# State-space layer: y added to x by an accumulating DMA, and a second group of states multiplied by C on GpSimd in 4 of 16 steps

**Profiler page.** One profiled execution on the slowest core, in us unless ns is written; L12 is line 12 of the kernel. 1 busy time (PEld: TensorE's weight loads), 2 busy tenths in 40 slices (PEclk: granted clock), 3 DMA queues, 4 the chain that ended last, 5 costly groups with the idle time before them and its releaser, 6 DMA issues.

```text
span 3829.1 us, 58209 instructions; the slowest of 8 cores (3814.9 to 3829.1 us)
## 1 busy us (share of the span) xinstructions
PE 3420.5 (89%) x17412; PEld 2259.7 (59%) x17412; DVE 2818.8 (74%) x3217; ACT 2177.5 (57%) x4062; POOL 1951.5 (51%) x1577
## 2 busy tenths in 40 slices
PE   6888888888878778888769999999997999999998
PEld 5777777777777677777664444444443444444443
DVE  4978999999998799999997777777775433433432
ACT  5878778788787787888875777777530000000000
POOL 4878989989898798998980222222210000000000
PEclk9787899989999899899989999999998999999999
DMA  6767575465654654656446887889647756655651
GB/s 207 234 196 227 167 220 171 162 220 176 211 175 151 220 169 176 210 165 231 154 176 219 258 259 261 277 278 289 226 142 216 184 136 164 159 144 151 160 160 50
DMA packets 336055, 741.78 MB, mean 194 GB/s; under 512 B 187264, under 2 KB 196096, under 8 KB 291200
## 3 DMA queue, kind: packets, MB, share of 16 engines
q1 hardware_dynamic: 314448, 645.52, 55.2%
q0 software_dynamic: 20912, 92.28, 7.3%
q10 hardware_dynamic: 384, 0.26, 0.0%
HBM read 577.28 MB, written 118.75 MB: 182 GB/s over the span
## 4 chain that ended last, share of the span: by engine, by line
PE 54%; DVE 21%; issue 10%; ACT 8%; DMA 3%; POOL 2%; DVEq 1%; ACTq 0%; SPq 0%; POOLq 0%
PE pb L1519 23%; PE pb L1500 22%; DVE pb L1068 11%; PE pb L1426 5%; DVE hcb L1084 5%; ACT pb L723 4%; DVE hcb L1068 2%; PE pb L1442 2%; PE pb L1408 2%; POOL ub L1292 1%; ACT wsl L654 1%; DMA wsl<-w1t 1%; DMA xq2t<-xq 1%; DVE bnst L999 1%; DVE dtb L1052 1%
## 5 line engine op out<-in xcount | busy, mean ns | idle before, releaser
L1292 POOL TENSOR_TENSOR ub<-dxt,bbf 128x1024 f32<-128x1024 f32 x512 | 1203.9, 2362 | 60.9 <-DMA bbf<-bc_s 38.3
L1426 PE MATMUL pb<-xlt,wxt 128*128 128x256 f32 x4096 | 978.5, 397 | 88.5 <-DVE dtb L1052 87.2
L1068 DVE TENSOR_TENSOR_SCAN pb<-pb,ub 128x1024 f32<-128x1024 f32 x384 | 880.3, 2292 | 111.4 <-ACT pb L723 81.9
L723 ACT ACTIVATE pb<-dtb,appT 128x255 f32<-128x255 f32 x2048 | 846.7, 460 | 203.0 <-DVE pb L1068 116.4
L1426 PEld LDWEIGHTS pb<-xlt,wxt 128*128 128x128 f32 x4096 | 799.4, 199 | 218.5 <-issue 107.8
L1500 PE MATMUL pb<-w1s,xq1t 128*128 128x512 fp8e4 x4096 | 892.9, 381 | 20.8 <-DVE hb L1198 20.8
L1519 PE MATMUL pb<-w2s,xq2t 128*128 128x512 fp8e4 x4096 | 884.2, 379 | 0.0
L1442 PE MATMUL pb<-identT,hcb 128*128 128x128 f32 x4096 | 580.6, 305 | 264.1 <-DVE hcb L1084 229.0
L1442 PEld LDWEIGHTS pb<-identT,hcb 128*128 128x128 f32 x4096 | 541.3, 160 | 306.8 <-issue 304.6
L1500 PEld LDWEIGHTS pb<-w1s,xq1t 128*128 128x128 bf16 x4096 | 402.1, 98 | 511.2 <-issue 33.8
L1519 PEld LDWEIGHTS pb<-w2s,xq2t 128*128 128x128 bf16 x4096 | 400.8, 98 | 483.3
(11 more groups left out here) (104 smaller groups left out, 2669.6 us busy)
## 6 DMA issues: line engine op xcount, KB each, us to landing
wxt<-wxpt SPq DMA_DIRECT2D x128, 1024.0 KB, 9.2
wsl<-w1t SPq DMA_DIRECT2D x72, 1024.0 KB, 7.4
wsl<-w2t SPq DMA_DIRECT2D x64, 1024.0 KB, 6.7
gp<-w2t SPq DMA_DIRECT2D x128, 512.0 KB, 5.8
g_s<-gb SPq DMA_DIRECT2D x256, 256.0 KB, 3.7
gp<-g_s SPq DMA_DIRECT2D x128, 512.0 KB, 4.9
w1r<-w1t POOLq DMA_DIRECT2D x112, 512.0 KB, 5.8
tok<-x SPq DMA_DIRECT2D x32, 1024.0 KB, 10.4
```

The costliest lines, as they stand in the source:

```text
L723: e.activation(out=a_ps[g % 2][:, n * TC + 1:(n + 1) * TC], in_=dtb[k % 3][:, 1:TC], func=AF.Exp, scale=app[:, dh * NST + s:dh * NST + s + ...
L1068: e.tensor_tensor_scan(out=out, data0=a_ps[g % 2], data1=ub[:, u:u + 4 * TC], initial=0.0, op0=ALU.mult, op1=ALU.add).then_inc(s_sc, 1)
L1292: e.tensor_mul(ub[:, at_:at_ + 4 * TC].rearrange("p (n t) -> p n t", n=4), dxt[k % 2].unsqueeze(1).to_broadcast([128, 4, TC]), bbf[:, j * ...
L1426: mm = e.matmul(x_ps, wxt[k % 2][:, dc * 128:(dc + 1) * 128], xlt[c % 2][:, dc * TC:(dc + 1) * TC], start=(dc == 0), stop=(dc == ND - 1))
```

**Starting point.**

| what | value |
|---|---|
| median of 3 runs | 3835.09 us (3832.68 to 4034.2) |
| profiled execution | 3830.64 us, span 3829.1 us |
| 60 to 2040 us, busy: VectorE (DVE) | 1810.82 us |
| the same: GpSimd (POOL) | 1728.45 us |
| the same: TensorE (PE) | 1631.54 us |
| the same: ScalarE (ACT) | 1573.88 us |
| granted TensorE clock there | 0.91 |
| 1 MB load of x (`tok<-x`), issue to landing | 10.4 us (median) |
| GpSimd additions of 128x512 | 15.1 us in all, 12 of them |

**Task.**

```python
# x: (8, 2048, 2048) float32, one sample per core
def ssm(x):                      # 16 states per channel
    x_proj = einsum('bld,ed->ble', x, W_xproj)
    dt, B, C = softplus(x_proj[..., :2048]), x_proj[..., 2048:2064], x_proj[..., 2064:]
    A = -exp(A_log)
    # over time t:
    h = exp(dt_t[..., None] * A) * h + dt_t[..., None] * B_t[:, None, :] * x_t[..., None]
    y_t = einsum('bdn,bn->bd', h, C_t) + D * x_t
x = x + layernorm(ssm(layernorm(x)))
x = x + layernorm(ffn(layernorm(x)))   # ffn: two layers with quantised input and weights, gelu between
```

**Change tried.** GpSimd no longer adds y to x for the first 7 chunks. It issues one or two DMAs a tile that read `ybf` and accumulate into `tok`, with a semaphore for each `tok` buffer that counts by 16; the last chunk stays on VectorE with its own semaphore. In steps 4, 7, 8 and 12 of each chunk, group 1 too is scanned into SBUF, and GpSimd copies its carry and multiplies it by C. The waits count the two engines' products by tables.

```diff
-YP = 8
-PG = 0
-DG = [j for j in range(4) if j != PG]
+PG2 = (4, 7, 8, 12)
+PGS = [(0, 1) if k % ND in PG2 else (0,) for k in range(NK)]
...
+    def c_done(e, k):
+        e.wait_ge(s_hc, hc_done[k + 1])
+        e.wait_ge(s_mp, mp_done[k + 1])
...
+    def r1_ready(e, tb):
+        if tb < NTB - 2:
+            e.wait_ge(s_r1[tb % 2], 16 * r1_done[tb % 2][tb // 2 + 1])
+        else:
+            e.wait_ge(s_r1v, sum(len(yruns(NCH - 1)) for _ in range(tb % 2 + 1)))
...
-    def y_add(e, p, tt, pieces):
+    def y_ready(e, p, tt):
         e.wait_ge(s_yn, yn_done[2 * p + tt + 1])
         e.wait_ge(s_tl[tt], 16 * min(2 * p + 3, 2 * NCH))
-        for b, d, n in pieces:
+
+    def pool_y_add(e, p, tt):
+        y_ready(e, p, tt)
+        for b, d, n in yruns(p):
+            at_ = tt * YR * 128 + b * 128
+            e.dma_start(out=tok[tt][:, d * 128:(d + n) * 128],
+                        in_=ybf[:, at_:at_ + n * 128],
+                        accum_op=ALU.add).then_inc(s_r1[tt], 16)
...
         def scan(k, j):
...
-            if j == PG:
+            if j in PGS[k]:
                 out = hcb[:, g % HR * 4 * TC:(g % HR + 1) * 4 * TC]
                 if g >= HR:
                     e.wait_ge(s_ys, (g - HR) // 4 + 1)
             else:
                 out = h_ps
-                if 3 * k + DG.index(j):
-                    e.wait_ge(s_hc, 3 * k + DG.index(j))
+                if c_count(k, j) >= 2:
+                    e.wait_ge(s_hc, c_count(k, j) - 1)
...
-                    if j != PG:
+                    if j not in PGS[k]:
                         carry(k, j)
                         times_c(k, j)
...
             if c >= 1 and dh in (2, 3):
-                y_add(e, c - 1, dh - 2, ypieces(c - 1)[:1])
-            pool_carry(e, k, PG)
-            pool_times_c(e, k, PG)
+                pool_y_add(e, c - 1, dh - 2)
+            for j in PGS[k]:
+                pool_carry(e, k, j)
+                pool_times_c(e, k, j)
             if k + 1 < NK:
                 pool_u(e, k + 1, 2)
                 pool_u(e, k + 1, 3)
                 pool_fix(e, k + 1, 1)
-            if c >= 1 and dh in (2, 3):
-                y_add(e, c - 1, dh - 2, ypieces(c - 1)[1:])
...
     def pe_ysum(e, k):
-        e.wait_ge(s_hc, 3 * (k + 1))
-        e.wait_ge(s_mp, k + 1)
+        c_done(e, k)
```

More of the change, by code:

```diff
@@ L265, in build_nc @@
     s_ye = sem("y_ev")
-    s_r1 = sem("r1_out")
+    s_r1 = [sem(f"r1_added{i}") for i in range(2)]
+    s_r1v = sem("r1_out")
     s_rst = [sem(f"r1_st{i}") for i in range(2)]
@@ L333, in yruns, with c_count @@
         return [(b, 0, n)] + ([(0, n, ND - n)] if n < ND else [])
-    def ypieces(p):
-        return [(b + i, d + i, min(YP, n - i)) for b, d, n in yruns(p) for i in range(0, n, YP)]
+    hc_done = [0]
+    mp_done = [0]
+    for k in range(NK):
+        hc_done.append(hc_done[-1] + 4 - len(PGS[k]))
+        mp_done.append(mp_done[-1] + len(PGS[k]))
+    def c_done(e, k):
+        e.wait_ge(s_hc, hc_done[k + 1])
+        e.wait_ge(s_mp, mp_done[k + 1])
+    def c_count(k, j):
+        if j in PGS[k]:
+            return mp_done[k] + PGS[k].index(j) + 1
+        return hc_done[k] + sum(i not in PGS[k] for i in range(j + 1))
     yn_done = [0]
-    r1_done = [0]
+    r1_done = [[0], [0]]
     for tb in range(NTB):
         yn_done.append(yn_done[-1] + len(yruns(tb // 2)))
-        r1_done.append(r1_done[-1] + len(ypieces(tb // 2)))
+    for p in range(NCH - 1):
+        for tt in range(2):
+            r1_done[tt].append(r1_done[tt][-1] + len(yruns(p)))
+    def r1_ready(e, tb):
[3 more added lines that the diff above has]
+            e.wait_ge(s_r1v, sum(len(yruns(NCH - 1)) for _ in range(tb % 2 + 1)))
     def misc_bank(i):
@@ L413, in sp_c_load @@
     def sp_c_load(e, c, g):
[L414 to L417, removed]
+        if c >= 1 and g not in PGS[c * ND - 1]:
+            e.wait_ge(s_hc, c_count(c * ND - 1, g))
+        if c >= 1:
+            k = max(i for i in range(c * ND) if g in PGS[i]) if g < 2 else -1
+            if k >= 0:
+                e.wait_ge(s_mp, c_count(k, g))
         e.dma_start(out=cbf[:, g * 1024:(g + 1) * 1024],
@@ L422, in sp_r1_store @@
     def sp_r1_store(e, tb):
-        e.wait_ge(s_r1, r1_done[tb + 1])
+        r1_ready(e, tb)
         e.dma_start(out=r1_h[tb, :, :], in_=tok[tb % 2]).then_inc(s_rst[tb % 2], 16)
@@ L428, in sp_q_transpose @@
         if tb >= NTB - 2:
-            e.wait_ge(s_hc, 3 * NK)
-            e.wait_ge(s_mp, NK)
+            e.wait_ge(s_hc, hc_done[NK])
+            e.wait_ge(s_mp, mp_done[NK])
             dst = xq1t[:, tb * D:(tb + 1) * D]
@@ L451, in sp_ssm @@
         sp_wxt(e, 2)
-        for g in DG + [PG]:
+        for g in (1, 2, 3, 0):
             sp_c_load(e, 0, g)
@@ L491, in sp_ssm @@
                 sp_b_loads(e, c + 1, 2, 4)
-                for g in ([1, 0, 2, 3] if PG == 0 else range(4)):
+                for g in (1, 0, 2, 3):
                     sp_c_load(e, c + 1, g)
@@ L694, in act_y @@
         if k >= YR:
-            e.wait_ge(s_r1, r1_done[2 * ((k - YR) // ND + 1)])
+            r1_ready(e, 2 * ((k - YR) // ND))
+            r1_ready(e, 2 * ((k - YR) // ND) + 1)
         b = k % YR
@@ L741, in act_dxx, with dve_y_add @@
                      func=AF.Identity, scale=dpp[:, dh:dh + 1]).then_inc(s_dxx, 1)
-    def y_add(e, p, tt, pieces):
+    def y_ready(e, p, tt):
         e.wait_ge(s_yn, yn_done[2 * p + tt + 1])
         e.wait_ge(s_tl[tt], 16 * min(2 * p + 3, 2 * NCH))
-        for b, d, n in pieces:
+    def pool_y_add(e, p, tt):
[5 more added lines that the diff above has]
+                        accum_op=ALU.add).then_inc(s_r1[tt], 16)
+    def dve_y_add(e, p, tt):
+        y_ready(e, p, tt)
+        for b, d, n in yruns(p):
             at_ = tt * YR * 128 + b * 128
             t = tok[tt][:, d * 128:(d + n) * 128]
-            e.tensor_add(t, ybf[:, at_:at_ + n * 128], t).then_inc(s_r1, 1)
+            e.tensor_add(t, ybf[:, at_:at_ + n * 128], t).then_inc(s_r1v, 1)
     def act_ssm(e):
@@ L1027, in r_absmax @@
         def r_absmax(p, tt):
-            e.wait_ge(s_r1, r1_done[2 * p + tt + 1])
+            r1_ready(e, 2 * p + tt)
             ch.mark(e.tensor_reduce(amr[:, tt:tt + 1], tok[tt], AX.X, ALU.max,
@@ L1124, in ssm @@
             for tt in range(2):
-                y_add(e, p, tt, ypieces(p))
+                dve_y_add(e, p, tt)
             put(e.tensor_scalar(out=dq1[:, 0:NTB - 2], in0=dq1[:, 0:NTB - 2],
@@ L1303, in pool_q @@
         if c >= 1:
-            e.wait_ge(s_hs, 3 * (k - ND + 1))
-            e.wait_ge(s_hp, k - ND + 1)
+            e.wait_ge(s_hs, hc_done[k - ND + 1])
+            e.wait_ge(s_hp, mp_done[k - ND + 1])
         e.tensor_mul(qt[:, at_:at_ + NST], a0t[:, at_:at_ + NST],
@@ L1330, in pool_times_c @@
             e.wait_ge(s_cl[j], 16 * (c + 1))
-        e.wait_ge(s_hp, k + 1)
+        e.wait_ge(s_hp, c_count(k, j))
         h = hcb[:, at_:at_ + 4 * TC]
```

**Forecast.** VectorE was taken to bound the state-space stage, busy 1810.8 of 1980 us. Of 44 us moved off it, 33 remain without step 12, taken as about 30, giving 3806 us, between 3780 and 3840.

**Effect.** The kernel needs nearly the same time, 0.48% less.

The changed kernel takes 3814.55 us (median of 7 runs, 3810.05 to 4115.59), the kernel before 3835.09 us; the ratio is 0.9952, 95% interval 0.9938 to 0.9967. So it is faster, by 20.5 us between the medians (18 us by the ratio), where a gain of 29 had been forecast. Disturbed runs are left out of every ratio here.

What follows compares the result with a forecast made beforehand.

Steps and rivals of the forecast that it cites:

- 44 us is the ceiling: State-space stage: VectorE loses a product (1.22 us) and carry copy (0.155) in 4 steps of 8 chunks, at most 44 us.
- Step 12 may keep nothing: Last third of a chunk: VectorE already waits 29.0 us for ScalarE, so step 12's saving may vanish, leaving 33 us.
- GpSimd's lead in the ring of u: Steps 4, 7, 8: GpSimd needs about 16.4 us against VectorE's 15 to 16; its lead should mostly cover this.
- TensorE's sum over the states will wait for the second product: TensorE's sum waits for GpSimd's later second product, with little effect, as its projections run steps ahead; no size given.
- Taking the additions off GpSimd gives little by itself: GpSimd loses 52 and 15 us of additions, for little gain: VectorE waited 1.0 us a chunk for its fix of u.
- An accumulating DMA of 1 MB may need 15 to 20 us: Between first addition and ScalarE's square, 13.7 us free: a slower DMA stalls 5 us, 14 times, 70 us lost, 3875 us.

**Why the prediction was right in its range and wrong in some of its reasons.**

The prediction was 3806 us, within 3780 to 3840, a gain of some 29 us; 3814.55 us and 20.5 us were measured. The main cause of the outcome: of the 44 us of VectorE's work that were moved, 38 can reach the time, and GpSimd's doing the work costs about 20 of them. With GpSimd's second product cut to 16 of 1024 columns, VectorE's work unchanged, the kernel took 0.990 of the time before (0.9879 to 0.9922); with the whole product it takes 0.9952 (0.9938 to 0.9967). The difference, 20 us, is known to about 10 us either way.

- **VectorE paces the stage, and 44 us is the ceiling.** Right. VectorE's busy time fell by 39.6 us, and with GpSimd's load taken away 38 us reached the time.
- **Step 12 may keep nothing, as VectorE waits for ScalarE there, so 33 us are left.** Wrong step. Step 12 gave 6.8 us over the 8 chunks, and 8.8 with GpSimd's product cut short. VectorE's waits for the decays, the factors of its scans that ScalarE writes, did grow, from 86.6 to 103.2 us, but ScalarE had not become the limit: with the product cut short they were 89.1 us, and with the whole product in every chunk but the last 85.7. What made them 103.2 in the profiled execution of the changed kernel isn't shown.
- **GpSimd's lead in the ring of u, the inputs that it prepares for VectorE's scans, should mostly cover its 16.4 us a step against VectorE's 15 to 16.** The term that was mis-sized: I left 3 us of loss, and it was about 20. What was overlooked is the last chunk. VectorE has no statistics of a next chunk to take there in steps 7 and 8, which took 13.6 and 14.8 us in the kernel before, so 16.4 us of GpSimd pace it outright: the chunk takes 232.5 us where it took 228.1, 223.7 with the product cut short, and 228.9 with this chunk's product left on VectorE. That is 8.8 of the 20 us. In the other seven chunks the lead may well have covered most of it: there the profiles differ by 10 us with the product whole and cut, and by 9 us between two kernels with the same code in these chunks. The chain that ended last, in that chunk from step 8 on:

```profile
1874.27 0.14 POOL hst L1357
...
1874.45 0.08 issue
1874.55 0.10 POOL hcb L1367
1874.65 2.20 issue
1876.85 4.70 POOL ub L1326 x2
...
1881.74 0.06 POOL ub L1349
...
1881.90 0.74 POOL dxt L1313
```

  It runs on GpSimd, from step 7's second product (2.34 us from 1874.55 in the timeline, which the chain shows as 0.10 and 2.20 of "issue") through u of step 8 and its fix (L1349), to the first work for step 9. Meanwhile VectorE stood idle for the fix:

```profile
1882.18 2.30 DVE L1102 TENSOR_TENSOR_SCAN pb<-pb,ub 128x1024 f32<-128x1024 f32 x1 [3.19 <-POOL ub L1349]
```

- **TensorE's sum over the states will wait for the second product, with little effect, as its projections run steps ahead.** The wait grew from 33.5 to 46.9 us, and what it cost isn't shown; the reason given was not enough. TensorE has slack, but ScalarE copies y from that sum, VectorE takes statistics of y, and the ring of products comes free only with the sum. With the second product moved behind the next step's u, TensorE waited 128.5 us for it, ScalarE 71.1 us for the sum instead of 15.6, and the kernel took 1.0036 of the time before, 32 us more than with the product in its place.
- **Taking the additions off GpSimd gives little by itself.** Right: with the DMA alone the time is 0.9996 of before (0.9984 to 1.0008). What was missed is that it pays for the other part: with the product moved and the additions still on GpSimd the kernel took 1.0033, slower than before. GpSimd was then the busier engine, 1808.25 us of 1980 for VectorE's 1769.45. The two together are worth what neither is.
- **An accumulating DMA of 1 MB may need 15 to 20 us, against 13.7 us free.** It did not. A full megabyte landed in 9.6 us (median of 6), as a plain load of the same size from memory did (9.7); the slowest of all 22 took 12.5 us, and ScalarE's squares waited for none.

The sum came out near in part by luck, because two errors lean against each other: step 12 was written off though it paid, and GpSimd's lateness was written off though it cost more.

**What to carry to other kernels.**

When work moves from the pacing engine to one nearly as busy, price it on both sides: here 38 us of relief, less about 20 for the receiver. Look at who consumes the moved result as well as at the receiver's next task: with the product made late, VectorE's new waits were for ScalarE's copy of y (20.3 us) and for TensorE (13.6), though GpSimd was the late one, for each of them only passed it on. And a part that gives nothing alone (the additions as a DMA, 0.9996) can be what makes another part pay (1.0033 to 0.9952), so test parts in company as well as singly, and per stretch: in the last chunk, where the pacing engine had less to do, the move was a loss.

**What was unexpected of the hardware.**

An SBUF-to-SBUF DMA that adds was no slower than a load: 9.6 us for 1 MB, 7.5 us for 768 KB, 6.0 us for 256 KB (medians), beside other traffic. Its issue held GpSimd for 866 to 1188 ns (median 877), and the small carry copy right behind it took 0.83 us (median of 112 on the 8 cores) for the usual 0.19, so a tile costs GpSimd about 1.5 to 2.4 us for the 4.9 of the additions.

The Trainium skill, page "SBUF — State Buffer", section "SBUF: two separate sides", warns that GpSimd can't write its DMA descriptors while certain VectorE operations hold a shared port. The changed kernel shows no such stall: VectorE was busy 90% of the stage (1786.62 of 1980 us), no issue of the 22 took over 1188 ns, and none landed later than 12.5 us after it.
